# Layer zero of a four-layer graph network: message rows written sorted by source and summed in a stage of their own

## The chip, the cores and the metric

One core of one Trainium2 chip runs the whole program. The metric is the device time of one execution in microseconds, as the median of several runs.

## The reference

There are 12,500 nodes with 64 features and 212,500 edges; the edges come sorted by `dst`, and `src` is in no order. Four layers follow each other, each with a layer norm before it. Layer zero, where the change acts, is:

```
h    = relu(layernorm(x))
norm = deg_inv[src] * deg_inv[dst]            # deg counts the edges of each src
out  = segment_sum((h[dst] @ W) * norm[:, None], src)   # read by dst, summed by src
x    = x + out
```

Layers one to three gather rows by `src` and sum them by `dst`.

## The kernel before

The edges are cut into 1,664 tiles of 128, and eight tiles make a super-tile (208 of them). A preparation stage loads ids and features, counts degrees and stores the scaled features in a table `u_tab`. Layer zero's stage then goes through the super-tiles: because the edges are sorted by destination, a window of 128 table rows and one-hot matmuls on TensorE give the message rows. `same` (one-hot of equal sources) sums the rows of a tile that share a source, a row that has an earlier twin is sent to a spare place, and an indirect DMA of 128 rows with `compute_op=ALU.add` adds each tile into one of three partial tables in HBM; GpSimd issues these DMAs one tile after the other, and each waits for the one three tiles before it. A short stage loads the three tables, adds them, multiplies by `W`, adds to `x` and makes the tables of layer one.

Of the kernel before, what the change touches and what calls it, by code (L numbers as in the profile page):

```python
# [10 lines left out]
I32 = mybir.dt.int32  # L11
# [22 lines left out]
PARTS = 3  # L34
PART_ROWS = NP + P
# [11 lines left out]
assert SUPERS % RING == 0 and 0 < LAST_TILES <= K  # L47
# [29 lines left out]
def gnn_kernel(nc, x_in, src_steps, src_cols, dst_cols, edge_t, w0bd, w1ab, w1c, w2x, wihx, whx,  # L77
               w21, b21, w22, b22, eps_in, wl3, wr3b, out):
    with ExitStack() as ctx:
# [29 lines left out]
        parts_tab = nc.dram_tensor("parts_tab", [PARTS * PART_ROWS, F], F32).ap()  # L109
        parts = [parts_tab[k * PART_ROWS:(k + 1) * PART_ROWS, :] for k in range(PARTS)]  # L110
# [22 lines left out]
        spare_row = sb(ctx, "spare_row", [P, 1])  # L133
# [24 lines left out]
        slot_done = [[lasting_sem(f"slot_done{b}_{k}") for k in range(K)] for b in range(2)]  # L158
# [67 lines left out]
        srcf_at = sb(early, "srcf_at", [P, TILES])  # L226
        src_lo = sb(early, "src_lo", [P, TILES + K], BF16)
        src_hi = sb(early, "src_hi", [P, TILES + K], BF16)
        spare = sb(early, "spare", [P, TILES])
        earlier = sb(early, "earlier", [P, P])  # L230
        with ExitStack() as ph:
# [3 lines left out]
            JU = -(-(PAD_NODE + 1) // P)  # L235
# [4 lines left out]
            code_i = sb(ph, "code_i", [P, 2, TILES], I32)  # L240
            hi_b = sb(ph, "hi_b", [P, TILES], BF16)

# [24 lines left out]
            prep, spare_row_ready = sem("prep"), sem("spare_row_ready")  # L267
# [21 lines left out]
            with nc.Block() as block:  # L289
                @block.sync  # L290
                def _(sp):
# [11 lines left out]
                    sp.wait_ge(zeroed, 16 * PARTS)  # L303
# [4 lines left out]
                def _(pool):  # L308
# [5 lines left out]
                    pool.memset(acc_t[:, 0:(J + 1) * F], 0.0).then_inc(zeros_ready, 1)  # L314
                    for ahead in (src_lo, src_hi, dstf):
                        pool.memset(ahead[:, TILES:TILES + K], 0.0).then_inc(tails_set, 1)
# [5 lines left out]
                    pool.wait_ge(srcf_ready, 1)  # L322
                    for k in range(PARTS):
                        pool.tensor_scalar(srcf_at[:, k:TILES:PARTS], srcf[:, k:TILES:PARTS], float(k * PART_ROWS),
                                           None, ALU.add).then_inc(pool_coded, 1)
                    pool.wait_ge(spare_row_ready, 1)
                    pool.tensor_scalar(spare[:, :], srcf[:, :], -1.0, spare_row[:, 0:1], ALU.mult,
                                       ALU.add).then_inc(pool_coded, 1)
                    pool.wait_ge(his_coded, 2)
                    pool.tensor_scalar(src_hi[:, 0:TILES], hi_b[:, :], float(P), None, ALU.mult).then_inc(pool_coded, 1)  # L330

                @block.scalar
                def _(act):
                    loads = ((w0_sb, w0bd), (w1ab_sb, w1ab), (w2x_sb, w2x), (wihx_sb, wihx), (whx_sb, whx),
                             (w21_sb, w21), (b21_sb, b21), (w22_sb, w22), (wl3_sb, wl3), (wr3_sb, wr3b))
                    for tile, source in loads:
                        act.dma_start(tile[...], source).then_inc(w_loaded, 16)
# [36 lines left out]
                def _(dve):  # L374
# [10 lines left out]
                    def codes(tiles):  # L385

                        step(dve.tensor_scalar(code_i[:, 0, tiles], cols_i[:, 0, tiles], P - 1, None, ALU.bitwise_and))
                        step(dve.tensor_scalar(code_i[:, 1, tiles], cols_i[:, 0, tiles], 7, None, ALU.arith_shift_right))
                        settled()
                        step(dve.tensor_copy(src_lo[:, tiles], code_i[:, 0, tiles]))  # L390
                        dve.tensor_copy(hi_b[:, tiles], code_i[:, 1, tiles]).then_inc(his_coded, 1)
                        settled()
# [21 lines left out]
                    step(dve.tensor_scalar(earlier[:, :], iotab[:, :], pidx[:, 0:1], None, ALU.is_lt))  # L414
                    step(dve.tensor_scalar(at_row[:, 0:1], pidx[:, :], float(W), None, ALU.is_lt))
                    step(dve.tensor_scalar(at_row[:, 1:2], pidx[:, :], 2.0, None, ALU.add))
                    dve.tensor_scalar(spare_row[:, :], pidx[:, :], float(NP), None, ALU.add).then_inc(spare_row_ready, 1)
                    settled()
                    dve.sem_inc(idents, 1)
                    step(dve.tensor_tensor(at_row[:, 0:1], at_row[:, 0:1], at_row[:, 1:2], ALU.mult))  # L420
# [5 lines left out]
                    dve.wait_ge(his_coded, 1)  # L426
                    one_hots(0, FIRST)
                    codes(slice(FIRST_TILES, TILES))
                    dve.wait_ge(his_coded, 2)
# [41 lines left out]
                    dve.wait_ge(counted, UNITS)  # L471
                    step(dve.tensor_scalar(deg[:, 0, :], ps_deg[:, 0:J], 1.0, None, ALU.max))
                    step(dve.tensor_scalar(deg[:, 1, :], ps_deg[:, 0:J], 0.0, None, ALU.is_gt))
                    settled()
                    dve.sem_inc(deg_ready, 1)
                    dve.wait_ge(deg_rooted, 1)
# [7 lines left out]
                    dve.tensor_copy(dinv_j[:, :], ps_t[0:J, 0, :]).then_inc(dinv_turned, 1)  # L484

# [16 lines left out]
                def _(pe):  # L502
# [34 lines left out]

                    pe.wait_ge(dinv_ready, 1)
# [24 lines left out]
        with ExitStack() as ph:  # L563
# [5 lines left out]
            same = sb(ph, "same", [P, 2, K, P])  # L569
            dup = sb(ph, "dup", [P, K, P])  # L570
            ndup = sb(ph, "ndup", [P, 2, K])
            row_at = sb(ph, "row_at", [P, 2, K], I32)
            u_win = sb(ph, "u_win", [P, 2, F])
            d_win = sb(ph, "d_win", [P, 2, 1])
            msg = sb(ph, "msg", [P, 2, K, F])
            total = sb(ph, "total", [P, 2, K, F])
            ps_dst = psum(ph, "ps_dst", [P, K, P])
            ps_src = psum(ph, "ps_src", [P, K, P])
            ps_msg = psum(ph, "ps_msg", [P, 2, K, F])
            ps_tot = psum(ph, "ps_tot", [P, K, F])  # L580
            ps_earlier = psum(ph, "ps_earlier", [P, 4, P])

            win_in = [sem(f"l0_win_in{b}") for b in range(2)]
            win_x, rel_f, rel_ready, dst_spread, src_spread = (
                sem(f"l0_{n}") for n in ("win_x", "rel_f", "rel_ready", "dst_spread", "src_spread"))
            hot_ready, same_ready, dup_ready, ndup_ready, small, at_ready = (
                sem(f"l0_{n}") for n in ("hot_ready", "same_ready", "dup_ready", "ndup_ready", "small", "at_ready"))
            earlier_set = sem("l0_earlier_set")
            relx_ready, dstx_spread, hotx_ready, msgx_done = (
                sem(f"l0_{n}") for n in ("relx_ready", "dstx_spread", "hotx_ready", "msgx_done"))  # L590
            msg_main, msg_done, msg_copied, tot_done, tot_copied = (
                sem(f"l0_{n}") for n in ("msg_main", "msg_done", "msg_copied", "tot_done", "tot_copied"))
            with nc.Block() as block:
                @block.sync
                def _(sp):

                    dinv_of = dinv_tab.rearrange("j (p a) -> (j p) a", a=1)
                    sp.wait_ge(table_stored, 16 * CHUNKS)
                    sp.wait_ge(dinv_stored, 16)
                    for i in first_then_loop(sp, HALF):  # L600
                        for b in range(2):
                            s = 2 * i + b
                            base, more = window_parts(i, b, sp)
                            hold(sp, msg_done, s - 1)
                            sp.dma_start(d_win[:, b, :], dinv_of[bass.ds(base, P), :]).then_inc(win_in[b], 16)
                            sp.dma_start(u_win[:, b, :], u_tab[bass.ds(base, P), :]).then_inc(win_in[b], 16)
                            with sp.If(more > 0):
                                seen = before(sp, s)
                                with sp.Fori(0, more) as w:
# [6 lines left out]
                                    hold(sp, win_x, (seen + w + 1) * 32)  # L616

                @block.vector
                def _(dve):
# [8 lines left out]
                    dve.tensor_copy(ps_earlier[:, 0, :], earlier[:, :]).then_inc(earlier_set, 1)  # L628
                    dve.wait_ge(earlier_set, 1)
                    relate(0, 0)  # L630
                    for i in first_then_loop(dve, HALF):
                        for b in range(2):
                            s = 2 * i + b
                            tiles = bass.ds(s * K, K)
# [5 lines left out]
                            dve.wait_ge(win_in[b], 32 * i + 32)  # L640
# [3 lines left out]
                            need(dve, tot_done, s - 1)  # L644
                            dve.wait_ge(src_spread, s + 1)
                            dve.tensor_tensor(same[:, b, :, :], ps_src[:, :, :],
                                              srcf[:, tiles, None].to_broadcast([P, K, P]),
                                              ALU.is_equal).then_inc(same_ready, 1)


                            need(dve, ndup_ready, s)
                            dve.wait_ge(same_ready, s + 1)
                            dve.tensor_tensor(dup[:, :, :], same[:, b, :, :],
                                              ps_earlier[:, 0:1, :].to_broadcast([P, K, P]), ALU.mult).then_inc(dup_ready, 1)
                            need(dve, small, s)
                            dve.wait_ge(dup_ready, s + 1)
                            dve.tensor_reduce(ndup[:, 0, :], dup[:, :, :], AX_X, ALU.add).then_inc(ndup_ready, 1)
                            need(dve, at_ready, s)
# [131 lines left out]
        with ExitStack() as ph:  # L790
# [25 lines left out]
            with nc.Block() as block:  # L816
# [14 lines left out]
                def _(pool):  # L831
                    for g in range(GROUPS):
                        cols = slice(g * JG, (g + 1) * JG)
                        pool.wait_ge(part_in[chunk_of(g)], 16 * PARTS)
                        if g >= 3:
                            pool.wait_ge(agg_turned, g - 2)
# [918 lines left out]
```

## Time and profile before

| what | value |
|---|---|
| time, median of 3 runs | 9993.72 us (9990.05 to 9994.09) |
| time of the profiled execution | 10013.28 us |
| its span in the trace | 10011.5 us |
| POOL (GpSimd) busy | 7477.5 us, 75% |
| PE (TensorE) busy | 4829.4 us, 48% |
| DVE (VectorE) busy | 2977.8 us, 30% |
| ACT (ScalarE) busy | 660.1 us, 7% |
| granted TensorE clock, mean | 0.541 of 2.4 GHz |

A row of the profile names the source line, the engine, the operation and the tiles it writes and reads; busy is the time in which instructions ran, and what stands behind an arrow is what ended the wait before them. POOL's rows for an indirect DMA show the time in which it made the descriptors, not the transfer.

### The profile page before, as it was taken

What the parts mean: (1) busy time and instruction counts of PE and PEld (TensorE: products, weight loads), DVE (VectorE), ACT (ScalarE), POOL (GpSimd) and SP (SyncE); (2) the same over time, 40 slices, a digit from 0 to 9 for tenths busy, and PEclk for the clock granted to TensorE, in tenths of its full rate; (3) what the DMA queues carried; (4) which work ended last, traced back from release to release, by engine and by line L of the source; (5) the groups of instructions that cost most, each with busy time, mean ns of one, the idle gap of its engine ahead of it and who ended that gap; (6) DMA issues with size and microseconds to landing.
All of it is one profiled execution on the core that took longest, in us unless ns stands there. A gap on an engine that the chain in (4) does not pass through costs nothing. (4 is left out here: it accounts for less than half of the span.)

```text
span 10011.5 us, 119537 instructions
## 1 busy us (share of the span) xinstructions
PE 4829.4 (48%) x30833; PEld 4497.4 (45%) x30834; DVE 2977.8 (30%) x4806; ACT 660.1 (7%) x1678; POOL 7477.5 (75%) x6808
## 2 busy tenths in 40 slices
PE   6666666666666576666666522222222322222224
PEld 5555655555656466666666522222222322222223
DVE  9434433443433433333333411111111311111111
ACT  4000000000000100000000200000000100000000
POOL 0788888888888577777777677777777477777776
PEclk6555555555555655555555655555555555555555
DMA  2333333333333522222222111111111111111111
GB/s 79 20 20 20 20 20 20 20 20 20 20 20 20 84 43 42 42 42 42 41 42 42 27 27 26 26 27 27 26 26 27 31 27 27 26 26 27 27 26 34
DMA packets 704676, 307.80 MB, mean 31 GB/s; under 512 B 613265, under 2 KB 617379, under 8 KB 704227
## 3 DMA queue, kind: packets, MB, share of 16 engines
q0 software_dynamic: 398640, 218.14, 18.4%
q1 hardware_dynamic: 304268, 88.21, 4.0%
q10 hardware_dynamic: 1704, 0.69, 0.0%
q8 instruction: 29, 0.48, 0.0%
q14 instruction: 35, 0.29, 0.0%
HBM read 221.22 MB, written 85.30 MB: 31 GB/s over the span
## 5 line engine op out<-in xcount | busy, mean ns | idle before, releaser
L980 POOL DMA_INDIRECT h_rows<-h_tab,idx x3322 | 3170.9, 955 | 1116.4 <-issue 1012.0
L780 POOL DMA_INDIRECT parts_tab<-total,row_at x1661 | 2560.8, 1542 | 687.8 <-issue 491.6
L1532 PE MATMUL ps_seg<-hot,h_rows 128*64 128x80 f32 x6656 | 986.9, 342 | 3059.0 <-DMA h_rows<-h_tab,idx 2985.2
L1532 PEld LDWEIGHTS ps_seg<-hot,h_rows 128*64 128x64 f32 x6656 | 895.8, 226 | 3169.4 <-issue 2309.5
L980 POOL DMA_INDIRECT a_rows<-a_tab,idx x1661 | 1585.5, 955 | 548.1 <-issue 505.5
L1461 DVE TENSOR_TENSOR acc_t<-acc_t,ps_seg 64x80 f32 x416 | 95.7, 230 | 3058.2 <-PE ps_seg L1532 3058.2
L1152 PE MATMUL ps_seg<-hot,act_rows 128*65 128x80 f32 x3328 | 492.5, 341 | 659.6 <-ACT act_rows L1225 659.6
L1152 PEld LDWEIGHTS ps_seg<-hot,act_rows 128*65 128x65 f32 x3328 | 449.1, 229 | 705.9 <-issue 705.9
L692 PE MATMUL ps_dst<-identb,relb 128*128 128x128 bf16 x1672 | 215.9, 310 | 1068.5 <-DVE relb L626 1068.5
L1185 PE MATMUL ps_pre<-ends_w,ends_of 113*128 113x64 f32 x3328 | 714.2, 405 | 1.5 <-DVE ends_of L1095 1.5
L1185 PEld LDWEIGHTS ps_pre<-ends_w,ends_of 113*128 113x128 f32 x3328 | 703.7, 320 | 1.7 <-issue 1.7
L708 PE MATMUL ps_tot<-msg,same 128*128 128x64 f32 x3328 | 648.6, 376 | 97.4 <-issue 97.4
L708 PEld LDWEIGHTS ps_tot<-msg,same 128*128 128x128 f32 x3328 | 619.1, 287 | 146.0 <-issue 146.0
L692 PEld LDWEIGHTS ps_dst<-identb,relb 128*128 128x128 bf16 x1672 | 161.0, 141 | 1104.8 <-DVE relb L626 1102.3
L727 PE MATMUL ps_msg<-u_win,hot_t 128*128 128x64 f32 x3328 | 646.5, 376 | 1.4 <-DVE hot_t L641 1.4
L727 PEld LDWEIGHTS ps_msg<-u_win,hot_t 128*128 128x128 f32 x3328 | 628.1, 290 | 1.6 <-issue 1.6
L1130 DVE TENSOR_TENSOR pre<-ps_pre,a_rows 128x512 f32<-128x512 f32 x208 | 143.9, 692 | 976.5 <-DMA a_rows<-a_tab,idx 944.3
L665 DVE TENSOR_TENSOR row_at<-ndup,srcf_at 128x8 int32<-128x8 f32 x208 | 35.2, 169 | 1336.7 <-DMA parts_tab<-total,row_at 1336.6
L698 PE MATMUL ps_src<-identb,src_lo 128*128 128x128 bf16 x1672 | 376.9, 314 | 0.0
L698 PE MATMUL ps_src<-identb,src_hi 128*128 128x128 bf16 x1672 | 376.9, 314 | 0.0
L1417 DVE TENSOR_TENSOR hot<-ps_iota,rel 128x640 f32<-128x640 f32 x416 | 343.1, 825 | 62.4 <-DVE rel L1450 9.0
L641 DVE TENSOR_SCALAR hot_t<-ps_dst,at_row,d_win 128x1024 f32<-128x1024 f32 x208 | 279.6, 1344 | 253.7 <-PE ps_dst L692 251.0
(189 smaller groups left out, 5376.1 us busy)
## 6 DMA issues: line engine op xcount, KB each, us to landing
h_rows<-h_tab,idx POOLq DMA_INDIRECT x3322
ends_of<-edge_t SPq DMA_DIRECT2D x208, 132.0 KB
parts_tab<-total,row_at POOLq DMA_INDIRECT x1661, 3.2
a_rows<-a_tab,idx POOLq DMA_INDIRECT x1661
parts_tab<-acc_t SPq DMA_DIRECT2D x3, 3360.0 KB
idx<-src_steps SPq DMA_DIRECT2D x624, 4.0 KB, 1.6
u_win<-u_tab SPq DMA_DIRECT2D x208, 32.0 KB
ends_w<-b_tab SPq DMA_DIRECT2D x208, 20.0 KB
```

Source lines behind the costliest of these rows:

```text
L641: dve.tensor_scalar(hot_t[:, b, :, :], ps_dst[:, :, :], at_row[:, 0:1], d_win[:, b, 0:1], ALU.is_equal, ALU.mult).then_inc(hot_ready, 1)
L692: last = pe.matmul(ps_dst[:, k, :], relb[:, b, k:k + 1].to_broadcast([P, P]), identb[:, :], start=True, stop=True)
L698: last = pe.matmul(ps_src[:, k, :], of_node[:, bass.ds(s * K + k, 1)].to_broadcast([P, P]), identb[:, :], start=(half == 0), stop=(half == 1))
L708: last = pe.matmul(ps_tot[:, k, :], same[:, b, k, :], msg[:, b, k, :], start=True, stop=True)
L727: last = pe.matmul(ps_msg[:, b, k, :], hot_t[:, b, k, :], u_win[:, b, :], start=(k == 0), stop=False, skip_group_check=True)
L780: pool.indirect_dma_start(parts_tab[:, :], bass.IndirectOffsetOnAxis(ap=row_at[:, b, k:k + 1], axis=0), total[:, b, k, :], None, compute_o ...
L980: pool.indirect_dma_start(dest[:, r, k, :], None, table[:, :], bass.IndirectOffsetOnAxis(ap=idx[:, r, k:k + 1], axis=0)).then_inc(landed[r ...
L1130: dve.tensor_tensor(pre[:, b, :, :], ps_pre[:, b, :, :], a_rows[:, r, :, :], ALU.add).then_inc(pre_added, 1)
L1152: last = pe.matmul(ps_seg[0:F + 1, b, 0, 0:W], act_rows[:, b, k, :], hot[:, b, k, :], start=(k == 0), stop=(k == K - 1))
L1185: last = pe.matmul(ps_pre[:, b, k, :], ends_of[:, r, k, :], ends_w[:, r, :], start=(k == 0), stop=False, skip_group_check=True)
L1417: return dve.tensor_tensor(hot[:, b, :, :], ps_iota[:, 0:1, 0:W].to_broadcast([P, K, W]), offsets[:, :, None].to_broadcast([P, K, W]), ALU ...
L1532: last = pe.matmul(ps_seg[0:F, b, 0, 0:W], rows_of[:, r, k, :], hot[:, b, k, :], start=(k == 0), stop=(k == K - 1))
```

## The change

In place of three tables that are added into, there is one table `sorted_tab` of 253,952 rows of 65 floats: 64 of message and the source's number. Each node owns a run of places in it, rounded up to a multiple of four, and runs stand in the order of nodes. The preparation stage fills this table (66.0 MB in 16 DMAs, where three DMAs of 3.4 MB filled the partial tables), and works out the first place of each node from the degrees. Layer zero's stage keeps a running count of each node's next place in PSUM (`ps_next`); for each tile it copies the count, adds the tile's one-hots to it and reads the place of each edge out of the copy. Each message row is written by an indirect DMA without an add. A new stage reads the sorted table in 124 spans of 2,048 rows, adds groups of four rows, and sums them by node with one-hot matmuls into `acc_t`, transposed. The stage after it takes its sums from `acc_t` and not from HBM.

```diff
+ROW = F + 1
+SHARE = 4
+GT = 4
+SPAN_GROUPS = GT * P
+SPAN_ROWS = SHARE * SPAN_GROUPS
+SPANS = -(-(-(-(EP + (SHARE - 1) * JU * P) // SPAN_ROWS)) // 4) * 4
...
-                    for k in range(PARTS):
-                        sp.dma_start(parts[k].rearrange("(p j) f -> p (j f)", p=P),
-                                     acc_t[:, 0:(J + 1) * F]).then_inc(zeroed, 16)
+                    fills = sorted_tab.rearrange("(c p r) f -> c p (r f)", c=FILLS, p=P)
+                    for c in range(FILLS):
+                        sp.dma_start(fills[c], acc_t[:, 0:FILL_ROWS * ROW]).then_inc(zeroed, 16)
...
-                    sp.wait_ge(zeroed, 16 * PARTS)
+                    sp.wait_ge(zeroed, 16 * FILLS)
...
# layer zero's stage, DVE: `same`, `dup`, `ndup` of 128 x 1024 go; these come
+                    def codes(b, s, loaded):
+                        tiles = bass.ds(s * K, K)
...
+                        dve.tensor_tensor(one_lo[:, b, :, :], ps_const[:, 1:2, :].to_broadcast([P, K, P]),
+                                          lo_f[:, tiles, None].to_broadcast([P, K, P]), ALU.is_equal).then_inc(coded, 1)
+                        dve.tensor_tensor(one_hi[:, b, :, :], ps_const[:, 1:2, 0:JU].to_broadcast([P, K, JU]),
+                                          hi_f[:, tiles, None].to_broadcast([P, K, JU]), ALU.is_equal).then_inc(coded, 1)
+                        hold(dve, lo_in[b], loaded)
+                        for k in range(K):
+                            dve.scalar_tensor_tensor(out=dup[:, b, k, :], in0=lo_row[:, b, k * P:(k + 1) * P],
+                                                     scalar=lo_f[:, bass.ds(s * K + k, 1)], in1=ps_const[:, 0, :],
+                                                     op0=ALU.is_equal, op1=ALU.mult).then_inc(coded, 1)
+                    def places(i, r, h):
...
+                        dve.tensor_tensor(picked[:, h, :, :], ps_at[:, h, :, 0:JU],
+                                          one_hi[:, r % 2, K // 2 * h:K // 2 * (h + 1), :], ALU.mult).then_inc(at_read, 1)
+                        dve.tensor_reduce(at_f[:, h, :], picked[:, h, :, :], AX_X, ALU.add).then_inc(at_summed, 1)
+                        dve.tensor_copy(row_at[:, r, K // 2 * h:K // 2 * (h + 1)], at_f[:, h, :]).then_inc(at_ready, 1)
...
# TensorE: the `ps_src` spread and the `ps_tot` products go; for each tile this comes
+                    def place(b, s, k):
...
+                        hold(pe, next_kept, K * s + k + 1)
+                        pe.matmul(ps_next[:, 0:JU], one_lo[:, b, k, :], one_hi[:, b, k, :], start=False, stop=False,
+                                  skip_group_check=True).then_inc(next_added, 1)
...
+                        pe.matmul(ps_at[:, h, q, 0:JU], lo_t[:, b, k, :], next_at[:, k % 2, :], start=True, stop=False,
+                                  skip_group_check=True)
+                        pe.matmul(ps_at[:, h, q, 0:JU], dup[:, b, k, :], one_hi[:, b, k, :], start=False, stop=True,
+                                  skip_group_check=True).then_inc(at_done, 1)
...
                             for k in range(K):
+                                place(b, s, k)
...
                                 last = pe.matmul(ps_msg[:, b, k, :], hot_t[:, b, k, :], u_win[:, b, :], start=(k == 0),
...
# ScalarE, for each tile and super-tile
+                    def keep_next(t, k):
+                        hold(act, next_added, t + 1)
+                        hold(act, at_done, t - 1)
+                        nc.scalar.activation(next_at[:, k % 2, :], ps_next[:, 0:JU], ACT.Copy).then_inc(next_kept, 1)
...
# GpSimd
                             for k in range(tiles_of(s)):
-                                if k >= PARTS:
-                                    hold(pool, slot_done[b][k - PARTS], 16 * i + 16)
-                                else:
-                                    hold(pool, slot_done[1 - b][k + K - PARTS], 16 * i + (16 if b else 0))
+                                if k % (K // 2) == 0:
+                                    hold(pool, at_ready, 2 * s + k // (K // 2) + 1)
                                 pool.indirect_dma_start(
-                                    parts_tab[:, :], bass.IndirectOffsetOnAxis(ap=row_at[:, b, k:k + 1], axis=0),
-                                    total[:, b, k, :], None, compute_op=ALU.add).then_inc(slot_done[b][k], 16)
+                                    sorted_tab[:, :], bass.IndirectOffsetOnAxis(ap=row_at[:, r, k:k + 1], axis=0),
+                                    msg[:, r, k, :], None).then_inc(sent[r], 16)
...
# the new stage, one span: SyncE loads, DVE and GpSimd add four rows to one, DVE makes one-hots, TensorE sums
+                            sp.dma_start(landed_rows[:, r, :, :, :].rearrange("p g n f -> p (g n f)"),
+                                         sorted_tab[bass.ds(s * SPAN_ROWS, SPAN_ROWS), :]
+                                         .rearrange("(p n) f -> p (n f)", p=P)).then_inc(landed[r], 16)
...
+                            dve.tensor_tensor(pairs[:, r % 2, :, :, :], landed_rows[:, r, :, 0:2, 0:F],
+                                              landed_rows[:, r, :, 2:4, 0:F], ALU.add).then_inc(paired, 1)
+                            one_hots(r, span_base[:, bass.ds(s, 1)]).then_inc(hot_ready, 1)
...
+                            pool.tensor_tensor(shares_of[:, b, :, :], pairs[:, b, :, 0, :], pairs[:, b, :, 1, :],
+                                               ALU.add).then_inc(grouped, 1)
...
+                        for k in range(GT):
+                            last = pe.matmul(ps_seg[0:F, b, 0, :], shares_of[:, b, k, :], hot[:, b, k, :], start=(k == 0),
+                                             stop=(k == GT - 1))
...
+                        dve.tensor_tensor(cols, cols, ps_seg[0:F, b, 0, :], ALU.add).then_inc(acc_done, 1)
...
# the stage after it: the loads of the parts, their adds and their transposes go
-                            last = pe.matmul(ps_out[:, g % AB, 2 * q:2 * q + 2, :].rearrange("p a f -> p (a f)"),
-                                             agg_t[:, g % AB, q, :], w0_sb[:, :], start=True, stop=True)
+                            last = pe.matmul(ps_out[:, g % AB, q, :], acc_t[0:F, j * P:(j + 1) * P], w0_sb[0:F, 0:F],
+                                             start=True, stop=True)
```

## Rows read from the trace of the kernel before

**Rows 1.** Section 5 of the page: busy, mean ns of one; idle before, what ended it.

```profile
L980 POOL DMA_INDIRECT h_rows<-h_tab,idx x3322 | 3170.9, 955 | 1116.4 <-issue 1012.0
L780 POOL DMA_INDIRECT parts_tab<-total,row_at x1661 | 2560.8, 1542 | 687.8 <-issue 491.6
```

**Rows 2.** Timeline of layer zero's stage, 1000 to 1034 us: start, duration, engine, line.

```profile
1004.71 1.04 PE L692 MATMUL ps_dst<-identb,relb 128*128 128x128 bf16 x8 [7.52 <-DVE relb L626]
...
1009.00 1.22 DVE L653 TENSOR_TENSOR dup<-same,ps_earlier 128x1024 f32<-128x1024 f32 x1
...
1011.59 3.62 PE L727 MATMUL ps_msg<-u_win,hot_t 128*128 128x64 f32 x16
...
1015.91 0.60 ACT L764 ACTIVATE msg<-ps_msg 128x512 f32<-128x512 f32 x1 [3.14 <-PE ps_msg L744]
1016.55 1.54 POOL L780 DMA_INDIRECT parts_tab<-total,row_at  x1 [0.30 <-issue]
```

**Rows 3.** Windows: each engine's busy us, then granted clock, DMA share, GB/s.

```profile
0.00:60.00 60.00, 29.08 (x329) 25.33 (x331) 58.52 (x59) 36.21 (x251) 20.19 (x20) 0.90 0.81 269
```

More of the change, by code:

```diff
@@ L108, in gnn_kernel @@
         h3_tab = nc.dram_tensor("h3_tab", [NP, F], F32).ap()
-        parts_tab = nc.dram_tensor("parts_tab", [PARTS * PART_ROWS, F], F32).ap()
-        parts = [parts_tab[k * PART_ROWS:(k + 1) * PART_ROWS, :] for k in range(PARTS)]
+        sorted_tab = nc.dram_tensor("sorted_tab", [SORTED_ROWS, ROW], F32).ap()
+        lo_tab = nc.dram_tensor("lo_tab", [SUPERS + 1, ST], BF16).ap()
         cnt_tab = nc.dram_tensor("cnt_tab", [J, P], F32).ap()
@@ L154, in hold @@
                 eng.sem_inc(passed, 1)
-        slot_done = [[lasting_sem(f"slot_done{b}_{k}") for k in range(K)] for b in range(2)]
+        sent = [lasting_sem(f"sent{r}") for r in range(RING)]
         dinv_stored = lasting_sem("dinv_stored")
@@ L321, in _ @@
                     pool.tensor_copy(srcf[:, :], cols_i[:, 0, :]).then_inc(srcf_ready, 1)
[L322 to L330, printed above, removed]
+                    pool.wait_ge(rows_masked, 1)
+                    pool.tensor_copy(rows_lo[:, :, :], rows_i[:, :, :]).then_inc(lo_rows_ready, 1)
+                    pool.wait_ge(his_coded, 4)
+                    pool.tensor_copy(hi_f[:, 0:TILES], hi_b[:, :]).then_inc(pool_coded, 1)
+                    pool.tensor_copy(lo_f[:, 0:TILES], src_lo[:, :]).then_inc(pool_coded, 1)
                 @block.scalar
@@ L586, in gnn_kernel @@
[L586 to L592, printed above, removed]
+            lo_in = [sem(f"l0_lo_in{b}") for b in range(2)]
@@ L597, in _ @@
                     dinv_of = dinv_tab.rearrange("j (p a) -> (j p) a", a=1)
+                    sp.dma_start(lo_row[:, 0, :], lo_tab[0:1, :].to_broadcast([P, ST])).then_inc(lo_in[0], 16)
                     sp.wait_ge(table_stored, 16 * CHUNKS)
                     sp.wait_ge(dinv_stored, 16)
[L600 to L603, printed above, removed]
+                    for i in first_then_loop(sp, TURNS):
+                        for r in range(RING):
+                            s = RING * i + r
+                            b = r % 2
+                            base, more = window_parts_of(s, sp)
                             hold(sp, msg_done, s - 1)
@@ L616, in _ @@
                                     hold(sp, win_x, (seen + w + 1) * 32)
+                    for b in range(2):
+                        sp.wait_ge(lo_in[b], 16 * (SUPERS // 2 + (b == 0)))
                 @block.vector
@@ L635, in _ @@
+                    dve.tensor_copy(ps_const[:, 0, :], later[:, :]).then_inc(consts_set, 1)
+                    dve.tensor_copy(ps_const[:, 1, :], iotab[:, :]).then_inc(consts_set, 1)
+                    dve.wait_ge(consts_set, 2)
+                    relate(0, 0)
+                    codes(0, 0, 16)
+                    for i in first_then_loop(dve, TURNS):
+                        for r in range(RING):
+                            s = RING * i + r
+                            b = r % 2
                             word = dve.value_load(meta[0:1, bass.ds(s, 1)], min_val=0, max_val=BASE_MAX * PACK + PACK - 1)
@@ L694, in spread @@
                         last.then_inc(dst_spread, 1)
-                        hold(pe, same_ready, s)
-                        for k in range(K):
-                            for half, of_node in enumerate((src_lo, src_hi)):
-                                last = pe.matmul(ps_src[:, k, :], of_node[:, bass.ds(s * K + k, 1)].to_broadcast([P, P]),
-                                                 identb[:, :], start=(half == 0), stop=(half == 1))
-                        last.then_inc(src_spread, 1)
@@ L712, in _ @@
                     pe.sem_inc(dstx_spread, 1)
                     pe.sem_inc(msgx_done, 1)
+                    pe.matmul(ps_next[:, 0:JU], ident[:, :], first_at[:, :], start=True, stop=False,
+                              skip_group_check=True).then_inc(next_added, 1)
                     spread(0, 0)
-                    for i in first_then_loop(pe, HALF):
-                        for b in range(2):
-                            s = 2 * i + b
+                    for i in first_then_loop(pe, TURNS):
+                        for r in range(RING):
+                            s = RING * i + r
+                            b = r % 2
@@ L718, in _ @@
                             word = pe.value_load(meta[0:1, bass.ds(s, 1)], min_val=0, max_val=BASE_MAX * PACK + PACK - 1)
                             more = word % PACK
[L720 to L726 removed]
+                            for k in range(K):
+                                place(b, s, k)
+                                if k == 0:
+                                    need(pe, msg_copied, 2 * (s - 1))
+                                    hold(pe, win_in[b], 64 * i + 32 * (r // 2 + 1))
+                                    pe.wait_ge(hot_ready, s + 1)
@@ L757, in _ @@
-                    for i in first_then_loop(act, HALF):
-                        for b in range(2):
-                            s = 2 * i + b
-                            if not (isinstance(s, int) and s == 0):
-                                copy_total(1 - b, s - 1, i if b else i - 1)
+                    def keep_next(t, k):
+                        hold(act, next_added, t + 1)
+                        hold(act, at_done, t - 1)
+                        nc.scalar.activation(next_at[:, k % 2, :], ps_next[:, 0:JU], ACT.Copy).then_inc(next_kept, 1)
@@ new lines, in _ @@
+                    for h in range(2):
+                        square_lo(0, 0, h, 16)
+                        turn_lo(0, 0, h)
+                    keep_next(0, 0)
+                    for i in first_then_loop(act, TURNS):
+                        for r in range(RING):
+                            s = RING * i + r
+                            b = r % 2
+                            for k in range(K):
+                                keep_next(K * s + k + 1, k + 1)
+                                if k in (0, 2):
+                                    square_lo(1 - b, s + 1, k // 2, 32 * i + 16 * ((r + 1) // 2 + 1))
+                                if k in (1, 3):
+                                    turn_lo(1 - b, s + 1, k // 2)
+                            nc.scalar.activation(acc_t[0:F, bass.ds(s * F, F)], zero_t[0:F, 0:F], ACT.Copy).then_inc(cleared, 1)
+                            hold(act, sent[r], LANDED * i)
+                            nc.scalar.activation(msg[:, r, :, F], srcf[:, bass.ds(s * K, K)], ACT.Copy).then_inc(msg_copied, 1)
@@ L783, in _ @@
-                    for b in range(2):
-                        for k in range(K):
-                            pool.wait_ge(slot_done[b][k], 16 * (HALF - (b == 1 and k >= LAST_TILES)))
+                                    sorted_tab[:, :], bass.IndirectOffsetOnAxis(ap=row_at[:, r, k:k + 1], axis=0),
+                                    msg[:, r, k, :], None).then_inc(sent[r], 16)
+                    for r in range(RING):
+                        pool.wait_ge(sent[r], LANDED * TURNS - 16 * (K - LAST_TILES) * (r == RING - 1))
@@ L786, in gnn_kernel, with span_parts, _, one_hots @@
         end_stage()
         early.close()
+        with ExitStack() as ph:
+            SPAN_TURNS = SPANS // RING
+            landed_rows = sb(ph, "landed_rows", [P, RING, GT, SHARE, ROW])
+            pairs = sb(ph, "pairs", [P, 2, GT, 2, F])
+            shares_of = sb(ph, "shares_of", [P, 2, GT, F])
+            hot = sb(ph, "hot0", [P, 2, GT, P])
+            heads = sb(ph, "heads", [1, SPANS + 1])
+            head_rows = sb(ph, "head_rows", [1, 2, SPANS])
+            more_r = sb(ph, "more_r", [1, 2, SPANS], I32)
+            span_meta = sb(ph, "span_meta", [1, SPANS], I32)
+            span_base = sb(ph, "span_base", [P, SPANS + 1])
+            base_x = sb(ph, "base_x", [P, 1])
+            one_row = sb(ph, "one_row", [1, P])
+            ps_seg = psum(ph, "ps_seg0", [P, 2, 4, P])
+            ps_iota = psum(ph, "ps_iota0", [P, 4, P])
+            ps_base = psum(ph, "ps_base0", [P, 4 * P])
+            landed = [sem(f"s0_landed{r}") for r in range(RING)]
+            (heads_in, tail_set, one_set, iota_set, meta_step, base_spread, base_kept, paired, hot_ready, grouped, seg_main,
+             seg_past, acc_done, sums_past, segx_hot, segx_done) = (
+                sem(f"s0_{n}") for n in ("heads_in", "tail_set", "one_set", "iota_set", "meta_step", "base_spread",
+                                         "base_kept", "paired", "hot_ready", "grouped", "seg_main", "seg_past", "acc_done",
+                                         "sums_past", "segx_hot", "segx_done"))
+            def span_parts(s, eng):
+                word = eng.value_load(span_meta[0:1, bass.ds(s, 1)], min_val=0, max_val=BASE_MAX * PACK2 + PACK2 - 1)
+                return word // PACK2, word % PACK2
+            with nc.Block() as block:
+                @block.sync
+                def _(sp):
+                    first_rows = sorted_tab.rearrange("(a s r) f -> a s (r f)", a=1, r=SPAN_ROWS)
+                    sp.dma_start(heads[:, 0:SPANS, None], first_rows[:, :, F:ROW], allow_slow_non_contiguous=True).then_inc(heads_in, 16)
+                    for i in first_then_loop(sp, SPAN_TURNS):
+                        for r in range(RING):
+                            s = RING * i + r
+                            hold(sp, paired, s - RING + 1)
+                            hold(sp, hot_ready, s - RING + 1)
+                            hold(sp, sums_past, s - RING + 1)
+                            sp.dma_start(landed_rows[:, r, :, :, :].rearrange("p g n f -> p (g n f)"),
+                                         sorted_tab[bass.ds(s * SPAN_ROWS, SPAN_ROWS), :]
+                                         .rearrange("(p n) f -> p (n f)", p=P)).then_inc(landed[r], 16)
+                @block.gpsimd
+                def _(pool):
+                    for i in first_then_loop(pool, SPAN_TURNS):
+                        for r in range(RING):
+                            s = RING * i + r
+                            b = r % 2
+                            hold(pool, seg_main, s - 1)
+                            hold(pool, seg_past, s - 1)
+                            hold(pool, paired, s + 1)
+                            pool.tensor_tensor(shares_of[:, b, :, :], pairs[:, b, :, 0, :], pairs[:, b, :, 1, :],
+                                               ALU.add).then_inc(grouped, 1)
+                @block.vector
+                def _(dve):
+                    def one_hots(r, base):
+                        return dve.scalar_tensor_tensor(
+                            out=hot[:, r % 2, :, :], in0=ps_iota[:, 0:1, :].to_broadcast([P, GT, P]), scalar=base,
+                            in1=landed_rows[:, r, :, 0, F:ROW].to_broadcast([P, GT, P]), op0=ALU.add, op1=ALU.is_equal)
+                    def accumulate(r, s):
+                        b = r % 2
+                        base, more = span_parts(s, dve)
+                        cols = acc_t[0:F, bass.ds(base, P)]
+                        hold(dve, acc_done, s)
+                        hold(dve, seg_main, s + 1)
+                        dve.tensor_tensor(cols, cols, ps_seg[0:F, b, 0, :], ALU.add).then_inc(acc_done, 1)
+                        with dve.If(more > 0):
+                            hold(dve, acc_done, s + 1)
+                            dve.tensor_copy(base_x[:, :], span_base[:, bass.ds(s, 1)])
+                            dve.drain()
+                            with dve.Fori(0, more) as w:
+                                dve.tensor_scalar(base_x[:, :], base_x[:, :], float(P), None, ALU.add)
+                                dve.drain()
+                                one_hots(r, base_x[:, 0:1]).then_inc(segx_hot, 1)
+                                dve.drain()
+                                seen = dve.value_load(more_r[0:1, 0, bass.ds(s, 1)], min_val=0, max_val=SPANS * PACK2)
+                                hold(dve, segx_done, seen + w + 1)
+                                far = acc_t[0:F, bass.ds(nc.s_assert_within(
+                                    base + (w + 1) * P, 0, BASE_MAX, skip_runtime_bounds_check_because=
+                                    "spans end with the window that holds the greatest source"), P)]
+                                dve.tensor_tensor(far, far, ps_seg[0:F, b, 0, :], ALU.add)
+                                dve.drain()
+                        dve.sem_inc(sums_past, 1)
+                    dve.tensor_copy(ps_iota[:, 0, :], iotab[:, :]).then_inc(iota_set, 1)
+                    dve.memset(one_row[:, :], 1.0).then_inc(one_set, 1)
+                    dve.memset(heads[:, SPANS:SPANS + 1], float(PAD_NODE)).then_inc(tail_set, 1)
+                    dve.wait_ge(iota_set, 1)
+                    dve.wait_ge(tail_set, 1)
+                    dve.wait_ge(heads_in, 16)
+                    dve.tensor_tensor(more_r[:, 0, :], heads[:, 1:SPANS + 1], heads[:, 0:SPANS],
+                                      ALU.subtract).then_inc(meta_step, 1)
+                    dve.wait_ge(meta_step, 1)
+                    dve.tensor_scalar(more_r[:, 1, :], more_r[:, 0, :], 7, None, ALU.arith_shift_right).then_inc(meta_step, 1)
+                    dve.wait_ge(meta_step, 2)
+                    dve.tensor_copy(head_rows[:, 0, :], more_r[:, 1, :]).then_inc(meta_step, 1)
+                    dve.wait_ge(meta_step, 3)
+                    dve.scalar_tensor_tensor(out=span_meta[:, :], in0=heads[:, 0:SPANS], scalar=float(PACK2),
+                                             in1=head_rows[:, 0, :], op0=ALU.mult, op1=ALU.add).then_inc(meta_step, 1)
+                    dve.tensor_tensor_scan(head_rows[:, 1, :], head_rows[:, 0, :], head_rows[:, 0, :], 0.0, ALU.add,
+                                           ALU.bypass).then_inc(meta_step, 1)
+                    dve.wait_ge(meta_step, 5)
+                    dve.tensor_tensor(more_r[:, 0, :], head_rows[:, 1, :], head_rows[:, 0, :],
+                                      ALU.subtract).then_inc(meta_step, 1)
+                    dve.wait_ge(base_spread, 1)
+                    dve.tensor_copy(span_base[:, :], ps_base[:, 0:SPANS + 1]).then_inc(base_kept, 1)
+                    dve.wait_ge(base_kept, 1)
+                    dve.wait_ge(meta_step, 6)
+                    for i in first_then_loop(dve, SPAN_TURNS):
+                        for r in range(RING):
+                            s = RING * i + r
+                            hold(dve, grouped, s - 1)
+                            hold(dve, landed[r], 16 * i + 16)
+                            dve.tensor_tensor(pairs[:, r % 2, :, :, :], landed_rows[:, r, :, 0:2, 0:F],
+                                              landed_rows[:, r, :, 2:4, 0:F], ALU.add).then_inc(paired, 1)
+                            hold(dve, seg_main, s - 1)
+                            one_hots(r, span_base[:, bass.ds(s, 1)]).then_inc(hot_ready, 1)
+                            if not (isinstance(s, int) and s == 0):
+                                accumulate((r - 1) % RING, s - 1)
+                    accumulate(RING - 1, SPANS - 1)
+                @block.tensor
+                def _(pe):
+                    def products(b):
+                        for k in range(GT):
+                            last = pe.matmul(ps_seg[0:F, b, 0, :], shares_of[:, b, k, :], hot[:, b, k, :], start=(k == 0),
+                                             stop=(k == GT - 1))
+                        return last
+                    def further_products(b, s):
+                        base, more = span_parts(s, pe)
+                        with pe.If(more > 0):
+                            seen = pe.value_load(more_r[0:1, 0, bass.ds(s, 1)], min_val=0, max_val=SPANS * PACK2)
+                            with pe.Fori(0, more) as w:
+                                hold(pe, segx_hot, seen + w + 1)
+                                products(b).then_inc(segx_done, 1)
+                            pe.drain()
+                        pe.sem_inc(seg_past, 1)
+                    pe.wait_ge(one_set, 1)
+                    pe.wait_ge(tail_set, 1)
+                    pe.wait_ge(heads_in, 16)
+                    pe.matmul(ps_base[:, 0:SPANS + 1], one_row[:, :], heads[:, :], start=True,
+                              stop=True).then_inc(base_spread, 1)
+                    pe.wait_ge(meta_step, 6)
+                    for i in first_then_loop(pe, SPAN_TURNS):
+                        for r in range(RING):
+                            s = RING * i + r
+                            hold(pe, acc_done, s - 1)
+                            hold(pe, sums_past, s - 1)
+                            hold(pe, grouped, s + 1)
+                            hold(pe, hot_ready, s + 1)
+                            products(r % 2).then_inc(seg_main, 1)
+                            if not (isinstance(s, int) and s == 0):
+                                further_products((r - 1) % 2, s - 1)
+                    further_products(1, SPANS - 1)
@@ L818, in _ @@
                 def _(sp):
-                    for c, cc in enumerate(norm.chunks):
-                        for k in range(PARTS):
-                            sp.dma_start(sums[k][:, cc, :], by_node(parts[k])[:, cc, :]).then_inc(part_in[c], 16)
                     for g in range(GROUPS):
```

262 lines of the change are left out of this document (133 added, 129 removed).

## Prediction

> Where the change acts, GpSimd sets the pace. Its scatters with an add follow one another without a pause, 1.54 us each and 0.30 us of issue [rows 1, 2], so a super-tile takes about 14.8 us and 208 of them 3080 us; VectorE and TensorE wait for it.
>
> The scatter without an add has no row. A gather of as many rows takes 955 ns [rows 1]; at that price eight scatters would need 10.1 us. Then TensorE becomes the limit. It keeps the spread (1.04 us) and the message products (3.62 us, 0.45 us a tile) [rows 2]. A tile's place adds two bf16 products of 98 columns, about 0.11 us each by the spread, and one f32 product, 0.45 to 0.57 us by the message products. With the closing product and about 1 us in which it waits for the next one-hots, I estimate 12 to 13 us, say 12.3, so 2560 us for the stage: 520 us less.
>
> The new stage gives most of that back. A span needs eight f32 passes on TensorE with 128 columns (about 2.2 us by [rows 2]), two VectorE operations of 512 columns (0.6 us each) and an accumulation, plus branches: about 3.1 us, so 385 us for 124 spans. The fill of 66 MB would last 245 us at 269 GB/s [rows 3]; the stage of before starts near 260 us, so I add 50 us. The stage behind saves about 35 us of loads and adds. The sum is 9994 - 520 + 385 + 50 - 35 = 9874 us.
>
> The strongest way to slower: the scatter costs 1.54 us because it writes scattered rows, not because it adds; then the stage keeps its 3080 us and the kernel takes about 10,390 us.
>
> I predict 9880 us, with a range of 9580 to 10,250 us; chances: faster by over 0.2% 0.60, within 0.2% 0.06, slower by over 0.2% 0.34.

## The result and the profile after

The kernel after the change takes 9814.78 us (median of 4 runs, 9812.36 to 9815.48) against 9992.51 us before: a ratio of 0.9822, 95% interval 0.9805 to 0.9839, so 1.8% faster.

| what | before | after |
|---|---|---|
| time of the profiled execution, us | 10013.28 | 9812.36 |
| its span, us | 10011.5 | 9810.3 |
| POOL busy, us | 7477.5 | 6580.3 |
| PE busy, us | 4829.4 | 5410.0 |
| DVE busy, us | 2977.8 | 3682.3 |
| ACT busy, us | 660.1 | 1559.1 |
| granted TensorE clock, mean | 0.541 | 0.516 |

The first question is what the scatter costs now. Section 5 of the page of after answers it, beside [rows 1]: busy, mean ns of one, then idle before.

```profile
L1193 POOL DMA_INDIRECT h_rows<-h_tab,idx x3322 | 3134.0, 943 | 1115.9 <-issue 1011.8
L872 POOL DMA_INDIRECT sorted_tab<-msg,row_at x1661 | 1590.1, 957 | 1115.8 <-DVE row_at L714 646.2
```

A scatter takes 957 ns in place of 1542. GpSimd now stands idle 646.2 us waiting for places from VectorE: 109.3 us once, ahead of the first scatter, and 537 us in 207 waits within the stage. It no longer sets the pace of its stage. The gather, whose code is untouched, went from 955 to 943 ns.

Then where the time went. Windows of both kernels, cut at layer zero's first scatter, at the first instruction of the stage that follows, where the stage behind begins, and at the first gather of layer one; columns are the stretch, its length, busy us of PE, PEld, DVE, ACT and POOL, then granted clock, DMA share and GB/s. Before: layer zero's stage, the stage behind it, layers one to three.

```profile
263.00:3337.90 3074.90, 1890.03 (x11993) 1805.90 (x11992) 1216.24 (x1653) 247.27 (x414) 2560.81 (x1661) 0.57 0.33 20
3337.90:3451.00 113.10, 64.36 (x312) 53.48 (x312) 57.15 (x82) 38.31 (x86) 46.64 (x53) 0.73 0.84 153
3451.00:10011.50 6560.50, 2713.53 (x16753) 2497.16 (x16753) 1451.27 (x2799) 269.42 (x545) 4845.42 (x5074) 0.52 0.16 32
```

After: layer zero's stage, the new stage, the stage behind it, layers one to three.

```profile
262.20:2863.50 2601.30, 2179.46 (x12002) 2095.59 (x12002) 1739.15 (x3933) 1147.94 (x3104) 1590.05 (x1661) 0.50 0.16 45
2863.50:3199.00 335.50, 240.12 (x994) 194.34 (x994) 204.88 (x382) 0.00 (x0) 89.59 (x124) 0.51 0.62 197
3199.00:3309.00 110.00, 92.86 (x364) 77.03 (x364) 44.19 (x56) 29.59 (x60) 20.57 (x26) 0.61 0.31 64
3309.00:9810.30 6501.30, 2733.55 (x16753) 2505.57 (x16753) 1440.82 (x2799) 269.30 (x545) 4790.26 (x5074) 0.52 0.17 33
```

Layer zero's stage lost 473.6 us, the new stage costs 335.5, the stage behind saves 3.1, the preparation 0.8, and layers one to three, where nothing was changed, save 59.2. The sum is 201.2 us, the difference of the two spans; the medians differ by 177.7 us, because the profiled execution of before ran 21 us above its median and that of after 2 us below its own.

What paces layer zero's stage now is seen in the timeline of after, one passage from a super-tile to the next (start, duration, engine, line; in brackets the idle time before).

```profile
1010.75 0.29 PE L779 MATMUL ps_at<-one_hi,dup 128*128 128x98 bf16 x1
...
1011.18 0.57 DVE L707 TENSOR_TENSOR picked<-ps_at,one_hi 128x392 f32<-128x392 f32 x1 [1.99 <-PE ps_at L779]
...
1011.71 1.06 PE L762 MATMUL ps_dst<-identb,relb 128*128 128x128 bf16 x8
1011.89 0.56 DVE L711 TENSOR_REDUCE at_f<-picked 128x4 f32<-128x392 f32 x1
...
1012.60 0.17 DVE L714 CAST row_at<-at_f 128x4 int32<-128x4 f32 x1
...
1013.91 1.34 DVE L731 TENSOR_SCALAR hot_t<-ps_dst,at_row,d_win 128x1024 f32<-128x1024 f32 x1 [1.14 <-issue]
...
1015.31 0.69 PE L799 MATMUL ps_msg<-u_win,hot_t 128*128 128x64 f32 x2 [1.87 <-DVE hot_t L731]
```

The destinations for the next one-hots are spread by 1012.77, and VectorE ends its reading of the old super-tile's places at that same moment. Only then comes its sequencer's work (by the kernel's text a branch and a load of a register), in which VectorE stands idle for 1.14 us, and then `hot_t`; TensorE, which has stood still, goes on at 1015.31. The one-hots before began at 1001.51, so a super-tile takes 12.40 us. GpSimd would need 8 x 1.26 = 10.1 us. Over the whole stage TensorE waits 410.6 us for `hot_t`, 2.0 us a super-tile, by section 5 of the page of after:

```profile
L799 PE MATMUL ps_msg<-u_win,hot_t 128*128 128x64 f32 x3328 | 1097.4, 434 | 410.6 <-DVE hot_t L731 410.6
```

In the new stage a span takes about 2.6 us, by the timeline of after.

```profile
3000.19 1.94 PE L1011 MATMUL ps_seg<-hot,shares_of 128*64 128x128 f32 x8 [0.67 <-POOL shares_of L933]
...
3001.74 0.72 POOL L933 TENSOR_TENSOR shares_of<-pairs 128x256 f32<-128x256 f32 x1 [1.85 <-PEq L1024]
3002.42 0.28 DVE L951 TENSOR_TENSOR acc_t<-acc_t,ps_seg 64x128 f32 x1 [0.60 <-PE ps_seg L1011]
...
3002.76 1.94 PE L1011 MATMUL ps_seg<-hot,shares_of 128*64 128x128 f32 x8 [0.63 <-POOL shares_of L933]
```

The eight passes take 1.94 us, and TensorE waits 0.63 us for GpSimd's sum of the next groups, which itself was released by TensorE's sequencer (line 1024, the semaphore that it raises behind its branch). That is read from the trace; no run took this stage apart.

### The profile page after: what moved, and what is told of

It reads as the page before. It is cut to its first block and busy times, and to the rows that moved or that the text cites. A ratio compares the mean times of both kernels' runs of the same rounds, so it can differ in the third digit from the quotient of the medians.

```text
span 9810.3 us, 142672 instructions
## 1 busy us (share of the span) xinstructions
PE 5410.0 (55%) x31869; PEld 5015.1 (51%) x31870; DVE 3682.3 (38%) x7469; ACT 1559.1 (16%) x4361; POOL 6580.3 (67%) x6906
## 5 line engine op out<-in xcount | busy, mean ns | idle before, releaser
L872 POOL DMA_INDIRECT sorted_tab<-msg,row_at x1661 | 1590.1, 957 | 1115.8 <-DVE row_at L714 646.2
L799 PE MATMUL ps_msg<-u_win,hot_t 128*128 128x64 f32 x3328 | 1097.4, 434 | 410.6 <-DVE hot_t L731 410.6
L777 PE MATMUL ps_at<-next_at,lo_t 128*128 128x98 f32 x3328 | 1184.7, 460 | 0.0
L799 PEld LDWEIGHTS ps_msg<-u_win,hot_t 128*128 128x128 f32 x3328 | 907.4, 334 | 493.3 <-DVE hot_t L731 472.4
L777 PEld LDWEIGHTS ps_at<-next_at,lo_t 128*128 128x128 f32 x3328 | 912.0, 334 | 1.2
L826 ACT ACTIVATE next_at<-ps_next 128x98 f32<-128x98 f32 x1665 | 420.1, 252 | 1247.5 <-PE ps_next L772 1236.3
L772 PE MATMUL ps_next<-one_hi,one_lo 128*128 128x98 bf16 x1664 | 479.1, 288 | 4.2 <-ACT next_at L826 4.2
L779 PE MATMUL ps_at<-one_hi,dup 128*128 128x98 bf16 x1664 | 479.2, 288 | 0.0
L698 DVE SCALAR_TENSOR_TENSOR dup<-lo_row,lo_f,ps_const 128x128 bf16<-128x128 bf16 x1672 | 448.8, 343 | 0.2 <-DMA lo_row<-lo_tab 0.2
L772 PEld LDWEIGHTS ps_next<-one_hi,one_lo 128*128 128x128 bf16 x1664 | 398.2, 239 | 4.5 <-issue 4.4
```

Of the source, the lines that this page charges most:

```text
L698: dve.scalar_tensor_tensor(out=dup[:, b, k, :], in0=lo_row[:, b, k * P:(k + 1) * P], scalar=lo_f[:, bass.ds(s * K + k, 1)], in1=ps_const[: ...
L772: pe.matmul(ps_next[:, 0:JU], one_lo[:, b, k, :], one_hi[:, b, k, :], start=False, stop=False, skip_group_check=True).then_inc(next_added, 1)
L777: pe.matmul(ps_at[:, h, q, 0:JU], lo_t[:, b, k, :], next_at[:, k % 2, :], start=True, stop=False, skip_group_check=True)
L779: pe.matmul(ps_at[:, h, q, 0:JU], dup[:, b, k, :], one_hi[:, b, k, :], start=False, stop=True, skip_group_check=True).then_inc(at_done, 1)
L799: last = pe.matmul(ps_msg[:, b, k, :], hot_t[:, b, k, :], u_win[:, b, :], start=(k == 0), stop=False, skip_group_check=True)
L826: nc.scalar.activation(next_at[:, k % 2, :], ps_next[:, 0:JU], ACT.Copy).then_inc(next_kept, 1)
```

## The experiments

**The add put back into the new kernel's scatter (add_back).**

```diff
-                                    msg[:, r, k, :], None).then_inc(sent[r], 16)
+                                    msg[:, r, k, :], None, compute_op=ALU.add).then_inc(sent[r], 16)
...
-                            nc.scalar.activation(msg[:, r, :, F], srcf[:, bass.ds(s * K, K)], ACT.Copy).then_inc(msg_copied, 1)
+                            nc.scalar.activation(msg[:, r, :, F], srcf[:, bass.ds(s * K, K)], ACT.Copy, bias=-float(PAD_NODE)).then_inc(msg_copied, 1)
```

> The kernel after the change with the add put back into its scatter, everything else kept: each row still goes to a place of its own; the last column is sent as source minus 12,500, so that the sum with the fill is the source's number. Theory 1 (the add sets the price of a scatter): a scatter takes 1.54 us again in place of 0.96 us, GpSimd paces the stage at 14.8 us per super-tile in place of 12.4 us, so the stage grows by about 475 us and the kernel takes about 10,290 us. Rival (the price went down for another reason: the waits between scatters, sorted places, the wider row): scatters stay near 0.96 us and the time stays at 9815 us. A second question is the 944 ns of a gather in the later layers, whose code is unchanged (955 ns before): if adds earlier in the program make later gathers slow, they take 955 ns here; if where code and tables lie does it, they stay at 944 ns or move on their own.

It took 10332.21 us, a ratio to before of 1.0343 (1.0325 to 1.036); the kernel before, measured again beside these runs, took 9990.05 us. Its page, section 5, and its windows of layer zero's stage and of layers one to three:

```profile
L1193 POOL DMA_INDIRECT h_rows<-h_tab,idx x3322 | 3158.9, 951 | 1115.7 <-issue 1011.6
L872 POOL DMA_INDIRECT sorted_tab<-msg,row_at x1661 | 2569.9, 1547 | 615.9 <-issue 504.5
```

```profile
262.70:3343.30 3080.60, 2179.51 (x12002) 2095.63 (x12002) 1728.89 (x3933) 1112.87 (x3104) 2569.90 (x1661) 0.50 0.41 38
3788.60:10327.40 6538.80, 2737.11 (x16753) 2508.41 (x16753) 1446.77 (x2799) 269.29 (x545) 4827.34 (x5074) 0.52 0.15 32
```

The add alone brings back 1547 ns and a stage of 3080.6 us, 479.3 us more than without it; rows, places and waits were those of the new kernel, so the rival falls. Layers one to three take 37.5 us more, at 951 ns a gather. Both together are 516.8 us, and the medians of the two kernels differ by 517.4 us.

The add also changes what GpSimd's queue holds. Section 3 of the page, after the change and with the add put back:

```profile
q0 software_dynamic: 212608, 218.99, 10.8%
q0 software_dynamic: 398640, 218.99, 16.7%
```

The bytes are the same, but there are 186,032 packets more, 112 for each of the 1,661 scatters. The old kernel with and without its add differs by the same count. That the longer time on GpSimd is the making of these packets fits, but was not tested.

That the record is time on GpSimd and not transfer is what the Trainium skill says, page "Perfetto Trace Analysis", section "DMA Instruction — SWDGE (GPSIMD)": the profiler's end of such an instruction is when the last of GpSimd's processors has written its descriptors, not when the data have moved. The trace agrees: in section 6 of this run's page the scatter lands 3.1 us after its issue, twice the 1547 ns of its record.

**The add taken out of the old kernel's scatter (add_away).**

```diff
-                                    total[:, b, k, :], None, compute_op=ALU.add).then_inc(slot_done[b][k], 16)
+                                    total[:, b, k, :], None).then_inc(slot_done[b][k], 16)
```

> The kernel before the change with the add left out of its scatter, so that a later row overwrites an earlier one in place of being added; the work of all engines stays otherwise. Theory 1 (the add sets the price): a scatter takes 0.96 us and 0.30 us of issue, GpSimd needs 10.1 us per super-tile, and the loop of VectorE and TensorE becomes the limit at 11 to 12.5 us: the stage gets 480 to 790 us shorter and the kernel takes 9200 to 9510 us. Rival (a scatter costs 1.54 us because it writes 128 rows to scattered places): the stage keeps its 14.8 us per super-tile and the kernel its 9993 us. Gathers of later layers: 944 ns if adds made them slow, 955 ns if not.

It took 9080.95 us, a ratio of 0.9089 (0.9074 to 0.9105). Its page, section 5, and its windows of the same two stretches:

```profile
L980 POOL DMA_INDIRECT h_rows<-h_tab,idx x3322 | 3134.2, 943 | 1115.2 <-issue 1011.8
L780 POOL DMA_INDIRECT parts_tab<-total,row_at x1661 | 1590.5, 958 | 789.7 <-issue 430.0
```

```profile
265.30:2471.30 2206.00, 1768.81 (x11999) 1711.54 (x11998) 1204.79 (x1650) 247.38 (x414) 1590.52 (x1661) 0.65 0.10 28
2580.60:9082.60 6502.00, 2711.22 (x16753) 2494.54 (x16753) 1451.02 (x2799) 269.39 (x545) 4790.48 (x5074) 0.52 0.15 32
```

The price of the scatter follows the add here too, 958 ns, with the old places, the old tables and the old waits. The stage takes 2206 us, 10.6 us a super-tile: faster than was expected (the kernel was put at 9200 to 9510 us), just above GpSimd's 10.1 us. So an add at no cost would have been worth 909 us, and the machinery that takes its place costs 734 us of them: 395.3 us in layer zero's stage (2601.3 against 2206.0) and 335.5 us in the new one, the rest in small differences. In the 395.3 us the lower granted clock (0.50 against 0.65) is included; no run separates it.

**VectorE's order changed in the new kernel (hot_first).** The core of the edit (the second half also no longer repeats a wait that the first half has made):

```diff
                             dve.tensor_scalar(hot_t[:, b, :, :], ps_dst[:, :, :], at_row[:, 0:1], d_win[:, b, 0:1],
                                               ALU.is_equal, ALU.mult).then_inc(hot_ready, 1)
+                            if not (isinstance(s, int) and s == 0):
+                                places(i if r else i - 1, (r - 1) % RING, 1)
                             relate(1 - b, s + 1)
                             codes(1 - b, s + 1, 32 * i + 16 * ((r + 1) // 2 + 1))
-                            for h in range(2):
-                                places(i, r, h)
+                            places(i, r, 0)
```

> The kernel after the change, with one change of order on VectorE: the places of a super-tile's second half are read out behind the next super-tile's one-hots (hot_t) and not ahead of them. All work is the same. Theory 2 (a loop from TensorE's last place product over VectorE's reading of places, its branch and loads of registers, and hot_t back to TensorE sets the 12.4 us): hot_t starts when the destinations are spread, TensorE waits 0.8 us for it in place of 1.9 us, a super-tile takes about 11.3 us, and the kernel about 9590 us. Rival (TensorE's own instructions at the granted clock of 0.50, or GpSimd, set the pace): no change, 9815 us within 20 us.

It took 9599.1 us, a ratio of 0.9608 (0.9592 to 0.9624), 215.7 us under the changed kernel. Its timeline, from one super-tile's one-hots to the next:

```profile
1008.19 1.34 DVE L732 TENSOR_SCALAR hot_t<-ps_dst,at_row,d_win 128x1024 f32<-128x1024 f32 x1 [2.36 <-PE ps_dst L765]
1009.45 0.56 DVE L707 TENSOR_TENSOR picked<-ps_at,one_hi 128x392 f32<-128x392 f32 x1
...
1009.59 0.69 PE L802 MATMUL ps_msg<-u_win,hot_t 128*128 128x64 f32 x2 [1.04 <-DVE hot_t L732]
...
1019.61 1.34 DVE L732 TENSOR_SCALAR hot_t<-ps_dst,at_row,d_win 128x1024 f32<-128x1024 f32 x1 [2.39 <-PE ps_dst L765]
```

`hot_t` now waits for TensorE's spread and for nothing else, and comes every 11.42 us in place of 12.40. All work and the granted clock (0.50) stayed, so neither TensorE's instructions alone nor GpSimd set the 12.40 us; the loop through VectorE did. Over the whole stage TensorE's wait for `hot_t` fell from 410.6 to 195.2 us, which is the gain of the kernel:

```profile
L802 PE MATMUL ps_msg<-u_win,hot_t 128*128 128x64 f32 x3328 | 1097.3, 433 | 195.2 <-DVE hot_t L732 195.2
```

```profile
262.90:2649.10 2386.20, 2179.59 (x12002) 2095.71 (x12002) 1746.43 (x3936) 1148.47 (x3104) 1590.16 (x1661) 0.50 0.17 49
```

What is left, 11.4 us, is 10.5 us of TensorE's work and 0.9 us of waiting for `hot_t`.

## Why the prediction was right, term by term

The prediction was 9880 us; 9814.78 us were measured. **The main cause is the price of the add in the indirect DMA.** With the add a scatter of 128 rows holds GpSimd for 1.54 us, without it for 0.96. This was shown both ways: the changed kernel with the add put back took 10,332 us in place of 9815, with 1547 ns a scatter; the kernel before with the add left out took 9081 us in place of 9990, with 958 ns. What keeps the change from more is that the replacement is expensive: of those 909 us it gives back 734.

The assumption that a scatter without an add costs what a gather does (955 ns) held: 957 ns. The strongest way to slower that was named, that the scattered writes and not the add made the 1.54 us, was wrong: with the add put back, rows written to the very same places as after the change cost 1547 ns again.

The term for layer zero's stage, 520 us less by 12.3 us a super-tile, measured 474 us less, with 12.40 us a super-tile. The size was right, in part by luck. The step "TensorE becomes the limit" was half the story: of the 12.3 us about 11.3 were its own work and 1 us its wait for the next one-hots. The work measured 10.5 us (2179.5 us busy over 208 super-tiles) and the wait 2.0 (410.6 us in all), so two errors offset each other. With one change of order on VectorE (the next one-hots made before the last places are read) the same work took 11.4 us a super-tile and the kernel 9599 us. TensorE's work stayed at 2179.6 us and its wait fell to 195.2 us. So 1 us of the 12.40, 216 us in all, belongs to a loop in which TensorE waits for VectorE, whose branch and register load come only after it has read the last places.

The new stage was put at 385 us and took 335.5: in the trace a span takes 2.6 us and not 3.1. The eight passes of TensorE took 1.94 us where about 2.2 were allowed. The rest is a wait of about 0.6 us for GpSimd's sum of the next groups, a step that the forecast did not have; that sum in turn waits for a semaphore that TensorE's sequencer raises behind its branch. No run took this stage apart.

The fill was given 50 us and cost nothing: the first scatter starts at 262.2 us, before at 263.0. The step that failed is its rate. It was taken as 269 GB/s, the mean of the first 60 us before the change, which hold the loads of the inputs as well (217 GB/s from 12 to 24 us, with the DMA engines busy all the time) and end idle. From 24 to 48 us, where the old fill ran alone, that same trace shows 429 GB/s. The 50 us did not follow even from 269 GB/s: begun at 27 us, as it was, the new fill would by this estimate have ended near 272 us, some 10 us past the stage's start. In the windows of after, the second and third of these rows, it runs at 428 to 429 GB/s and is nearly over by 180 us, behind the counting of degrees on VectorE, which is busy for 58 to 60 us of each 60:

```profile
0.00:60.00 60.00, 30.84 (x349) 26.92 (x351) 58.45 (x63) 32.01 (x234) 12.35 (x18) 0.73 1.02 341
60.00:120.00 60.00, 37.26 (x441) 32.32 (x440) 59.87 (x62) 46.27 (x293) 44.62 (x1) 0.59 1.00 429
120.00:180.00 60.00, 40.27 (x446) 34.92 (x446) 60.00 (x59) 24.94 (x104) 32.86 (x3) 0.53 1.00 428
180.00:240.00 60.00, 41.78 (x455) 36.23 (x453) 58.58 (x76) 0.29 (x1) 0.00 (x0) 0.56 0.31 79
```

The stage behind was to save 35 us of loads and adds and saved 3. In the trace it starts at once, without waiting for loads, but TensorE is then busy for 92.86 us of 110.0 at a mean granted clock of 0.61, where before it was busy 64.36 us of 113.1 at 0.73. Its products with `W` are now 208 instructions of 64 columns and 48.2 us; before, 104 of 128 columns took 21.9 us, and the transposes, which are gone, 13.6. That the clock and these smaller products together took up the saving is argued from these rows and was not tried.

One saving was in no term: layers one to three, whose code is unchanged, took 59.2 us less in the profiled executions. The changed kernel with the add put back lost 37.5 us of it again. So between a fifth (37.5 of 177.7 us) and three tenths (59.2 of 201.2 us) of the whole gain came from gathers that run 8 to 12 ns faster when no scatter with an add has run before them. The smaller figure is the safer one: the profiled execution of before ran 21 us above its median, about as much as the two figures differ.

So the direction and its cause were foreseen, but the nearness of the sum is partly luck. By the profiled executions the forecast gained 46 us too much in layer zero's stage and 32 in the stage behind, and lost 50 us too much in the new stage, 51 in the fill and 59 in the later layers that it did not have; it came to 120 us less, where the spans show 201 and the medians 178.

## What to carry to other kernels

Price the add of an indirect DMA by itself before building around it: one run without it says what its removal could at most bring, and what a replacement may cost. When a stage's pacing engine gets faster, look for the loop between the engines that were waiting; an engine that appears busy may still stand at the end of each turn for work that another one has put in the wrong order. Take a transfer's rate from a stretch that holds that transfer alone and leaves the DMA engines no pause.

## What the runs showed of the hardware

- An indirect DMA of 128 rows without an add held GpSimd 957 ns as a scatter of 260-byte rows, 958 ns as a scatter of 256-byte rows and 943 ns as a gather of 256-byte rows; with an add, 1542 ns (256 bytes) and 1547 ns (260 bytes). In both kernels the add put 112 packets more per scatter on GpSimd's queue, at the same bytes.
- Gathers later in the program took 955 and 951 ns in the two kernels whose layer zero scatters with an add, and 943 to 944 ns in the three whose layer zero doesn't, whatever the rest of the code was. What carries the difference across the stages stays open.
- TensorE's granted clock was 0.50 (1.2 GHz) throughout layer zero's stage in the changed kernel, where it was busy 84% of the time, and still 0.50 with VectorE's order changed, where it was busy 91%. In the old kernel it was 0.57 on average at 61% busy, and 0.65 at 80% with the add left out. So the old kernel's stage had the higher clock when it was busier, and the changed kernel's stage, busier than both, had the lowest; what decides it is not shown.
